# A gated delta-rule layer, two quantized FFNs and local attention on eight cores: reordered scan turn, paired evictions, and work moved across two stage borders

## The edit

A 16384-column buffer (zone) is kept through all stages, and buffers of each stage are laid into it, so that the layer-1 weights wqT and wkT can be loaded in the last turns of the scan. In the scan the centred keys come before the decays, and their scale (rk) is computed between the second and third exponential; VectorE reduces q's squares after it has made kh and kb. In each level the L.P products come after all L.M and L.N products, and ScalarE empties M and N of a level half in one 128x1024 activation where they lie in an even bank and the next one (level 4: both N halves). Gate runs 1 and 2 both stand behind level 4, level 5 comes before O and KU, and the sums stand behind level 4, behind O and at the end of the turn. In cc the eight fold pieces move to the beginning of turn 0, and the first attention tile (scores, softmax, values, normalization, quantization, transposes) runs in the turns 16 and 17 of cc, with its loads before. TensorE now waits at the border only for the instructions of cc to end. td is split over two buffers.

```diff
     gw_t = sb(es, "gw", 16384)
+    zone_t = sb(es, "zone", 16384)
...
-    xnf_t = sb(pa_es, "xnf", NT * 1024)
+    xnf_t = zone_t[:, 0:NT * 1024]
...
-    kr0_t = pair(ps_es, "kraw", 1024)
+    kr0_t = zone_t[:, 0:1024], zone_t[:, 1024:2048]
     vr0_t = pair(ps_es, "vraw", 2048)
-    ga_t = sb(ps_es, "ga", 2048, BF16, 64)
-    gb_t = sb(ps_es, "gb", 2048, BF16, 64)
-    xnb_t = pair(ps_es, "xnb", 1024)
-    gate_t = pair(ps_es, "gate", 2048)
+    ga_t = zone_t[0:64, 2048:4096]
+    gb_t = zone_t[0:64, 4096:6144]
+    xnb_t = zone_t[:, 6144:7168], zone_t[:, 7168:8192]
+    gate_t = zone_t[:, 8192:10240], zone_t[:, 10240:12288]
     gmb_t = pair(ps_es, "gmb", 1024, F32)
     e_t = pair(ps_es, "e", 2048, F32)
...
-    es_t = sb(ps_es, "es", 2048, F32)
+    es_t = zone_t[:, 12288:16384].bitcast(F32)
...
-    ml_t = pair(ps_es, "ml", 1024)
-    nl_t = pair(ps_es, "nl", 1024)
+    mn_t = pair(ps_es, "mn", 2048)
+    ml_t = mn_t[0][:, 0:1024], mn_t[1][:, 0:1024]
+    nl_t = mn_t[0][:, 1024:2048], mn_t[1][:, 1024:2048]
...
+    wqT_t = zone_t[:, 0:8192]
+    wkT_t = zone_t[:, 8192:16384]
...
-            return [(w, l, n, x) for x in (0, 1) for w in LEVEL[n]] if lev else []
-
-        f = [("E", a, i) for i in range(4)] + [("kc", a, i) for i in (0, 1)] if pre else []
+            first = [(w, l, n, x) for x in (0, 1) for w in LEVEL[n] if w != "L.P"]
+            return first + [("L.P", l, n, x) for x in (0, 1) if "L.P" in LEVEL[n]] if lev else []
+
+        f = [("kc", a, i) for i in (0, 1)] + [("E", a, i) for i in range(4)] if pre else []
...
-        f += [("G", a, 1)] if pre else []
         f += [("khT", a), ("kbT", a)] if pre else []
         f += [("U", r, i) for i in range(4)] if rec else []
         f += level(3)
         f += [("KK", a, i) for i in range(4)] if pre else []
         f += level(4)
-        f += [("G", a, 2)] if pre else []
+        f += [("G", a, 1), ("G", a, 2)] if pre else []
+        f += level(5)
         f += [("O", r, i) for i in range(4)] + [("KU", r, i) for i in (0, 1)] if rec else []
-        f += level(5)
         f += [("QK", l, i) for i in range(4)] if lev else []
         f += [("G", a, 3)] if pre else []
         f += [("PT", l), ("X", l, 0), ("X", l, 1)] if lev else []
...
+    def paired(f, g):
+
+        return PLACE[f] % 2 == 0 and PLACE[g] == PLACE[f] + 1
...
+            if l == NT - 1:
+                Y.wait_ge(*stwb.end())
+                Y.wait_ge(*pe("G", NT - 1, 3))
+                Y.dma_start(out=wqT_t, in_=s_wq1t).then_inc(*wcc["wq1t"].done())
+                Y.wait_ge(*ve("M", NT - 1, 3))
+                Y.wait_ge(*st_gate[0].end())
+                Y.wait_ge(*st_gate[1].end())
+                Y.dma_start(out=wkT_t, in_=s_wk1t).then_inc(*wcc["wk1t"].done())
...
-                    T_.wait_ge(*ac("out", "N0", l))
-                else:
+            if n == 0:
+                T_.wait_ge(*ve("M", l, 3))
+                T_.wait_ge(*ac("out", "N0", l))
+            fills = [(w, l, n, x) for x in (0, 1) for w in LEVEL[n] if w != "L.P"]
+            fills += [("L.P", l, n, x) for x in (0, 1) if "L.P" in LEVEL[n]]
+            for f in fills:
+                w, x = f[0], f[3]
+                if n:
                     if n <= 4:
                         T_.wait_ge(*ac("out", "L.M", l, n - 1, x))
                     T_.wait_ge(*ac("out", "L.N", l, n - 1, x))
-                    T_.wait_ge(*(ve("out", "L.P", l, n - 1, x) if n > 1 else ve("P0", l)))
-                for w in LEVEL[n]:
-                    f = (w, l, n, x)
-                    bank_free(T_, *f)
-                    for q in range(8):
-                        hh = 8 * x + q
-                        for b in (0, 1):
-                            ps_, cs = slice(64 * b, 64 * b + 64), hs(hh)
-                            Mb = m_t[ps_, hh * 128 + 64 * b:hh * 128 + 64 * b + 64] if n == 0 else M[ps_, cs]
-                            Nb = N[ps_, cs]
-                            lhsT, rhs = {"L.M": (Nb, Mb), "L.N": (Mb, Nb), "L.P": (Nb, P[ps_, cs])}[w]
-                            mm = T_.matmul(bank(*f)[ps_, hs(q)], lhsT, rhs, start=True, stop=True)
-                    mm.then_inc(*pe.done(*f))
+                    if w == "L.P":
+                        T_.wait_ge(*(ve("out", "L.P", l, n - 1, x) if n > 1 else ve("P0", l)))
+                bank_free(T_, *f)
+                for q in range(8):
+                    hh = 8 * x + q
+                    for b in (0, 1):
+                        ps_, cs = slice(64 * b, 64 * b + 64), hs(hh)
+                        Mb = m_t[ps_, hh * 128 + 64 * b:hh * 128 + 64 * b + 64] if n == 0 else M[ps_, cs]
+                        Nb = N[ps_, cs]
+                        lhsT, rhs = {"L.M": (Nb, Mb), "L.N": (Mb, Nb), "L.P": (Nb, P[ps_, cs])}[w]
+                        mm = T_.matmul(bank(*f)[ps_, hs(q)], lhsT, rhs, start=True, stop=True)
+                mm.then_inc(*pe.done(*f))
 
         def decays(a):
...
             if pre:
-                decays(a)
...
                     mm.then_inc(*pe.done("kc", a, i))
+                decays(a)
...
             if pre:
+                gate(a, 1)
                 gate(a, 2)
+            if lev:
+                level(l, 5)
             if rec:
...
-            for x in (0, 1):
-                for w in LEVEL[n]:
-                    if w != "L.P":
-                        S.wait_ge(*pe(w, l, n, x))
-                        dst = {"L.M": ml_t, "L.N": nl_t}[w][n % 2]
-                        S.activation(dst[:, x * 512:(x + 1) * 512], bank(w, l, n, x),
-                                     AF.Copy).then_inc(*ac.done("out", w, l, n, x))
+            if n == 4:
+                S.wait_ge(*pe("L.N", l, 4, 0))
+                S.wait_ge(*pe("L.N", l, 4, 1))
+                f, g = ("L.N", l, 4, 0), ("L.N", l, 4, 1)
+                if paired(f, g):
+                    o = PLACE[f] % 8 * 512
+                    S.activation(nl_t[0], banks[:, o:o + 1024], AF.Copy).then_inc(*ac.done("out", *f))
+                    ac.mark("out", *g)
+                else:
+                    for x in (0, 1):
+                        S.activation(nl_t[0][:, x * 512:(x + 1) * 512], bank("L.N", l, 4, x),
+                                     AF.Copy).then_inc(*ac.done("out", "L.N", l, 4, x))
+            for x in (0, 1) if n < 4 else ():
+                f, g = ("L.M", l, n, x), ("L.N", l, n, x)
+                cs = slice(x * 512, (x + 1) * 512)
+                if paired(f, g):
+                    o = PLACE[f] % 8 * 512
+                    S.wait_ge(*pe(*g))
+                    S.activation(mn_t[n % 2].rearrange("p (w c) -> p w c", w=2)[:, :, cs],
+                                 banks[:, o:o + 1024].rearrange("p (w c) -> p w c", w=2),
+                                 AF.Copy).then_inc(*ac.done("out", *f))
+                    ac.mark("out", *g)
+                else:
+                    for key, dst in ((f, ml_t), (g, nl_t)):
+                        S.wait_ge(*pe(*key))
+                        S.activation(dst[n % 2][:, cs], bank(*key), AF.Copy).then_inc(*ac.done("out", *key))
 
         def silu(a, n):
             if n == 0 and a >= 2:
...
             r, l, a = s, s + 1, s + 2
             rec, lev, pre = 0 <= r < NT, 0 <= l < NT, 0 <= a < NT
             if pre:
+                for i in (0, 1):
+                    S.wait_ge(*pe("kc", a, i))
+                    if i == 0 and l >= 1:
+                        S.wait_ge(*ve("ssq", l - 1))
+                    S.activation(sq_t[:, i * 512:(i + 1) * 512], bank("kc", a, i),
+                                 AF.Square).then_inc(*ac.done("ksq", a))
                 if a >= 2:
                     S.wait_ge(*ve("out", "QK", a - 2, 3))
                 for i in range(4):
                     S.wait_ge(*pe("E", a, i))
                     S.activation(e_t[a % 2][:, i * 512:(i + 1) * 512], bank("E", a, i),
                                  AF.Exp).then_inc(*ac.done("out", "E", a, i))
+                    if i == 1:
+                        S.wait_ge(*ve("ssk", a))
+                        S.activation(rk_t[a % 2], ssk_t[a % 2], AF.Ln, bias=1e-6).then_inc(*ac.done())
+                        S.wait_ge(*ac.last())
+                        S.activation(rk_t[a % 2], rk_t[a % 2], AF.Exp, scale=-0.5).then_inc(*ac.done("rk", a))
                 ac.mark("e", a)
-                for i in (0, 1):
-                    S.wait_ge(*pe("kc", a, i))
-                    if a >= 2:
-                        S.wait_ge(*ve("ssq", a - 2))
-                    S.activation(sq_t[:, i * 512:(i + 1) * 512], bank("kc", a, i),
-                                 AF.Square).then_inc(*ac.done("ksq", a))
             if lev:
                 level(l, 0)
                 S.wait_ge(*pe("qt", l))
                 S.wait_ge(*(ve("ssk", a) if pre else ve("ssq", l - 1)))
                 S.activation(sq_t, bankb("qt", l), AF.Square).then_inc(*ac.done("out", "qt", l))
             if pre:
-                S.wait_ge(*ve("ssk", a))
```

(201 more changed lines are left out.)

304 lines of the change are left out of this document (127 added, 177 removed).

## The computation

```python
# layer 0, attention half; one core has one b, T=2048, H=16, DK=64, DV=128
x = hidden * rsqrt(mean(hidden**2) + EPS) * norm_w
q, k, v = (causal_conv_silu(x @ w.T, cw) for w, cw in ((q_w, cq), (k_w, ck), (v_w, cv)))
beta = sigmoid(x @ b_w.T);  g = -exp(A_log) * softplus(x @ a_w.T + dt_bias)
k = k - mean(k);  q, k = l2norm(q) * DK**-0.5, l2norm(k)
def step(S, inp):                       # scan over T
    S = S * exp(gt)
    v_new = (vt - einsum('bhk,bhkv->bhv', kt, S)) * bt
    S = S + einsum('bhk,bhv->bhkv', kt, v_new)
    return S, einsum('bhk,bhkv->bhv', qt, S)
o = rmsnorm(o) * o_norm_w * silu(x @ g_w.T)
x = layernorm(hidden + (o @ o_proj_w.T) @ out_proj_w.T)
# layer 0, FFN half: Hadamard, 4-bit rows, ternary weight
x = layernorm(x + quant4(x @ Hadamard) @ ternary(weight).T)
# layer 1, attention half: window 257, blocks of 256
q, k, v = x @ Wq + bq, x @ Wk + bk, x @ Wv + bv
x = layernorm(x + local_attention(q, k, v))
# layer 1, FFN half: 8-bit rows, ternary weights, INNER = 4096
x = layernorm(x + bitlinear(silu(bitlinear(x, w_gate)) * bitlinear(x, w_up), w_down))
```

## The kernel as it stood

| | |
|---|---|
| measured, median of 2 runs | 2581.1 us (2574.34 and 2587.86) |
| the profiled execution's own time | 2566.4 us |
| its span on the slowest core (core 3) | 2564.9 us (other cores 2544.0 to 2561.8) |
| busy over the span: PE, DVE, ACT, POOL | 82%, 55%, 56%, 12% |
| 480 to 1084 us (scan, 604 us): PE, ACT, DVE busy | 487.73, 438.55, 344.35 us; granted clock 0.81 |
| 1150 to 1180 us (cc begins): PE busy, DMA share | 10.48 of 30 us, 0.91; clock 0.55 |
| 1180 to 1205 us: PE busy, DMA share | 12.25 of 25 us, 0.96; clock 0.73 |
| 1270 to 1700 us (cc): PE busy | 392.75 of 430 us, clock 0.97 |
| 1740 to 1780 us (cc ends, at begins): PE busy, DMA share | 9.52 of 40 us, 0.72; clock 0.63 |
| stores of the gate, one a turn, 16 of them | issued from 385.9 to 1085.4 us |
| ScalarE evictions of L.M and L.N, 128x512 (L925) | x128 of 625 ns, x160 of 630 ns |
| ScalarE evictions of 128x1024 f32 from PSUM (L1600) | 1.01 us (x2, 2.0 us) |

### Its profile

How to read it: one execution, slowest core, us unless ns; L and a number is a source line. 1 busy time by engine, 2 the same in 40 slices (tenths; PEclk the granted TensorE clock), 3 DMA queues, 4 the chain that set the end, 5 groups by cost and what they waited for, 6 DMA issues and landing times.

```text
span 2564.9 us, 58069 instructions; the slowest of 8 cores (2544.0 to 2564.9 us)
## 1 busy us (share of the span) xinstructions
PE 2105.1 (82%) x22280; PEld 1264.2 (49%) x22280; DVE 1422.2 (55%) x1893; ACT 1442.1 (56%) x1917; POOL 314.7 (12%) x199
## 2 busy tenths in 40 slices
PE   2699947777778888864899999983899999999997
PEld 2344425555556656653566666652344444444443
DVE  2489965455556556644455555542555555555552
ACT  5567757667767777755477777761333333333331
POOL 0000003113213122301022111210000000000000
PEclk9999978787887788756999999996999999999999
DMA  7931125554653455368366666665112112121011
GB/s 175 190 133 70 71 83 115 145 142 137 172 155 117 130 142 155 121 166 278 125 237 221 210 222 217 198 210 209 50 42 69 55 48 76 42 58 58 25 42 42
DMA packets 223402, 330.26 MB, mean 129 GB/s; under 512 B 146976, under 2 KB 160672, under 8 KB 215200
## 3 DMA queue, kind: packets, MB, share of 16 engines
q1 hardware_dynamic: 202736, 212.18, 27.6%
q0 software_dynamic: 13488, 64.04, 10.3%
q10 hardware_dynamic: 6912, 50.33, 5.8%
HBM read 260.17 MB, written 84.21 MB: 134 GB/s over the span
## 4 chain that ended last, share of the span: by engine, by line
PE 50%; DVE 23%; issue 11%; ACT 9%; DMA 6%; DVEq 0%; SPq 0%; ACTq 0%; POOL 0%; POOLq 0%
PE banks L2020 9%; PE banks L2007 8%; DVE cv_sb L478 7%; PE banks L734 6%; PE banks L1401 5%; PE banks L758 4%; PE banks L1451 2%; PE banks L1479 2%; DMA xt_sb<-xtok 2%; DMA s_q<-post_sb 1%; PE banks L1415 1%; DVE bt_sb L1117 1%; ACT g_sb L2086 1%; PE banks L747 1%; DMA on_sb<-s_o 1%
## 5 line engine op out<-in xcount | busy, mean ns | idle before, releaser
L2007 PE MATMUL banks<-gw_sb,xqT_sb 128*128 128x512 fp8e4 x1024 | 243.8, 381 | 19.4 <-ACT g_sb L2086 18.4
L2007 PE MATMUL banks<-wgu_sb,xqT_sb 128*128 128x512 fp8e4 x1024 | 241.9, 379 | 0.0
L478 DVE SCALAR_TENSOR_TENSOR cv_sb<-pre_sb,convs_sb,cv_sb 128x2048 f32<-128x2048 f32 x96 | 225.7, 2351 | 23.1 <-ACT cv_sb L380 13.4
L2020 PE MATMUL banks<-wqv_sb,hT_sb 128*128 128x512 fp8e4 x1024 | 228.0, 381 | 7.2 <-DMA hT_sb<-h_sb 7.2
L2175 DVE SCALAR_TENSOR_TENSOR h_sb<-banks,xs_sb,g_sb 128x512 bf16<-128x512 f32 x128 | 94.6, 748 | 191.9 <-ACT g_sb L2086 87.9
L2086 ACT ACTIVATE g_sb<-banks,xs_sb 128x512 bf16<-128x512 f32 x128 | 84.8, 686 | 181.5 <-PE banks L2007 139.6
L683 POOL TENSOR_TENSOR es_sb<-e_sb,c_strict_sb 128x2048 f32<-128x2048 f32 x16 | 72.3, 4516 | 795.8 <-ACT e_sb L948 795.8
L2007 PEld LDWEIGHTS banks<-gw_sb,xqT_sb 128*128 128x128 bf16 x1024 | 98.0, 98 | 139.8 <-issue 30.6
L2020 PEld LDWEIGHTS banks<-wqv_sb,hT_sb 128*128 128x128 bf16 x1024 | 100.0, 98 | 126.6 <-issue 10.5
L2007 PEld LDWEIGHTS banks<-wgu_sb,xqT_sb 128*128 128x128 bf16 x1024 | 100.2, 98 | 121.1 <-issue 0.5
L1041 DVE TENSOR_TENSOR pl_sb<-pl_sb,banks 128x512 bf16<-128x512 bf16 x128 | 85.6, 682 | 115.0 <-PE banks L734 114.5
(11 more groups left out here) (286 smaller groups left out, 4259.7 us busy)
## 6 DMA issues: line engine op xcount, KB each, us to landing
wf_sb<-wg ACTq DMA_DIRECT2D x16, 1024.0 KB, 7.8
wf_sb<-wu ACTq DMA_DIRECT2D x16, 1024.0 KB, 5.2
wf_sb<-wd ACTq DMA_DIRECT2D x16, 1024.0 KB, 5.2
wr_sb<-wg SPq DMA_DIRECT2D x32, 512.0 KB, 5.2
wr_sb<-wu SPq DMA_DIRECT2D x32, 512.0 KB, 4.9
wr_sb<-wd SPq DMA_DIRECT2D x32, 512.0 KB, 4.9
xt_sb<-xtok SPq DMA_DIRECT2D x16, 512.0 KB, 6.6
s_v<-post_sb SPq DMA_DIRECT2D x16, 512.0 KB, 2.6
```

The lines of the kernel that those rows point to most:

```text
L478: V.scalar_tensor_tensor(cv, pre[:, i:i + T], convs_t[:, jj * 4 + i:jj * 4 + i + 1], cv, OP.mult, OP.add).then_inc(*ve.done("cv", jj))
L2007: mm = T_.matmul(pb[bank], xqT_t[c % 2][:, k * 128:(k + 1) * 128], t[:, o:o + 512], start=(k == 0), stop=(k == NCH - 1))
L2020: mm = T_.matmul(pb[4 + half], hT_t[:, k * 128:(k + 1) * 128], td_t[:, o:o + 512], start=(k == 0), stop=(k == 31))
```

## Expected

The prediction took TensorE's idle time, not its work, to bound each of three stages; 48 + 24 + 26 = 98 us from 2581 gives 2483, set at 2490 us because overlapping gains seldom come whole, range 2445 to 2545.

## Timing with the edit

Run time went down by 1.2%.

| | before | changed |
|---|---|---|
| median | 2576.88 us (10 runs) | 2553.57 us (11 runs) |
| ratio to before, 95% interval | | 0.9878 [0.9843, 0.9912] |
| profiled execution, span of the slowest core | 2564.9 us | 2552.2 us |

The ratio makes 1.2%, some 31 us of 2577. The medians lie closer together than that, since both counts hold slow runs (some cores at a lower granted clock in the whole run) that the ratio leaves out. The forecast was 2490 us, in a range from 2445 to 2545.

What follows compares the result with a forecast made beforehand.

Steps and rivals of the forecast that it cites:

- The scan: Scan turns: keys brought forward and sums and a gate run moved off ScalarE's way save 3 us a turn, about 48 us.
- The waits for kh and khT: Scan: TensorE's largest named waits, 38.2 and 12.4 us; most of that was counted as won.
- The clock: Scan, 480 to 1084 us: granted clock given as 0.81, TensorE idle 116 of 604 us; no gain assigned to clock.
- The first two turns: Scan: not treated separately; the 3 us a turn was counted over all 16 turns.
- Paired evictions: Scan: 18 evictions of 0.63 us become 9 of about 1.01, 2.2 us less ScalarE; counted nothing to 1 us.
- Start of cc: Beginning of cc: folds fall into TensorE's idle time and two weight loads leave it; 24 of 28 us counted.
- Border to the last stage: From cc's last value projection to at's first gate product, 42.5 us: first tile runs in cc's tail; 26 us counted.

## Looking back

### Why the prediction was wrong

The changed kernel runs at 0.9878 [0.9843, 0.9912] of the kernel before, some 31 us less, where 2490 us, about 90 us less, was forecast. Direction right, size a third of it, and the chance of 0.82 was laid on a gain over 2% that didn't come.

**Main cause.** The reordered scan gave nothing. With the two stage borders as changed and the scan's whole order put back, the kernel took 0.9894 [0.9835, 0.9953] of the time before, the same as with the new order. And the largest reason that the runs found is a load that the new order uncovered. The centred keys now open a turn, but their load stood in its queue behind another load, which waits for the last gate run of the turn before. In the kernel before, 3.6 us of decay products lay between, and TensorE waited once in 16 turns; now it stood idle for 2.25 us at the end of each turn, and in that wait its granted clock fell from 1.00 to 0.50 in a turn looked at, so the keys and decays behind it ran slower (0.31 us for a key product in 83% of the cases, else 0.22). With nothing but that load moved ahead of the queue's wait the kernel took 0.9741 [0.9704, 0.9777], a further 36 us less. A full turn got 1.64 us shorter (47.16 to 45.52), and not by less idle time, which stayed at about 8.1 us, but by products at the higher clock.

**The scan, forecast 3 us a turn, 48 in all.** This is the step that failed: the forecast took TensorE's waits for kh (the scaled keys) and khT (their transpose), 2.5 and 0.8 us a turn, and counted most of them as time won, because the keys come earlier. A full turn gave 0.26 us (47.42 to 47.16), and the stretch from the end of the projections to the end of the scan went from 811.7 to 824.0 us. Its parts:

- *The waits for kh and khT.* The one for khT went; it was not the second largest, as the forecast had it, since TensorE also waited 24.2 us in 15 turns for the inverse (pf), which the reordering hardly touched (idle 0.98 and 0.88 us a turn in its stretch). The one for kh moved: up to level 1 (behind qt and G0) TensorE's idle time fell from 2.74 to 0.23 us, and in the head up to level 0 it rose from 0.01 to 1.89. The ring has eight PSUM banks, the keys' two come first in the new order, and the second half of level 0 takes just these two again, so kh, which empties them, is needed inside level 0 and not, as before, only at level 1. With the load early this wait grew to 3.95 us: all the idle time that one wait gave, the next took. With the old head of a turn (decays first) and all the rest changed, a turn took 46.27 us against 47.16, and the kernel 0.9781 [0.9741, 0.9822]. The forecast counted what the keys' scale rk gains by standing earlier on ScalarE and left out who waits for the banks.
- *The load of the keys* wasn't in the forecast at all, though the order of the queue was in the code: 2.25 us idle a turn.
- *The clock.* The forecast named 0.81 for the scan and counted only idle time. The waits taken out of the middle of a turn were in part paid back by slower products: qt, the first gate run and level 1 lost 2.51 us of idle time and gained 1.43 of busy time at a mean granted clock of 0.73 instead of 0.89.
- *Two instructions put side by side.* kb (kh times beta), a product of two SBUF tensors on VectorE, now starts up to 0.4 us after GpSimd's mask product and takes 5.2 to 5.5 us in each of 16 turns on all eight cores, where its median was 1.42. With the mask product made to wait for kb it took 1.23. That cost the first turn 4.3 us (29.1 against 24.8); in full turns nothing was seen, 47.37 against 47.16 us. In a turn that was read row by row kb ended 1.07 us after the mask product (811.80 against 810.73), close to the 1.23 us that it takes alone, so it was held until then. The Trainium skill, "SBUF — State Buffer", sections "Who interferes with whom" and "Summary: rules for kernel authors", says that a VectorE instruction with two SBUF inputs and a GpSimd instruction that reads SBUF contend, and that the one issued second is fully blocked until the first finishes. The traces agree.
- *The first two turns.* They were treated as two more of the same. They have little other work to hide a wait in, and grew from 20.7 to 29.1 and from 39.1 to 43.4 us, which alone is more than the 3 us that the twelve middle turns gained together. Of the first turn's 8.4 us, 4.3 went with kb's collision and, in another run, 4.0 with the keys' load moved. Against the old order under the same borders, the new one gained some 7 us in turns 3 to 14 and 9 at the scan's end, and lost some 15 in the first two turns and ahead of its first product, which is why the whole comes to nothing.
- *Paired evictions, forecast at 0 to 1 us a turn.* As far as the runs can tell this held: with single evictions the kernel took 0.9828 [0.9772, 0.9884], not to be told from the pairs, and its turns 47.24 us against 47.16. One of 128x1024 takes 1.035 us, as estimated from a neighbouring row (1.01).

**Start of cc, forecast 24 us.** From the end of the scan to the last output product 18.5 us were won (535.9 to 517.4). The folds (14.2 and 14.0 us) left the fuller turns of cc, and the wait for the first normalized tile was filled with them. Not all of it was free: the first output product began 41.5 us after the end of the scan, where it was 24.3. The mechanism was right. But with the old scan order and these borders the scan took 821.8 us against 811.7 before, and most of it in the last turns, where the two weight loads now stand beside others at a DMA share of 1.01 instead of 0.89. The forecast treated these loads as gone from cc and free elsewhere. The runs don't isolate that, and with the new order the scan's end got no longer (102.7 us from the head of the last full turn, 102.6 before, 112.1 with the old order).

**Border to the last stage, forecast 26 us.** The gap from cc's last projection to the first gate product fell by 39.7 us (44.8 to 5.1), and cc's last turns grew by 17.2 us (57.5 to 74.7) with the first attention tile's serial chain in them: 22.5 us net. Right, and near in size.

Together: +0.8 + 12.3 - 18.5 + 17.2 - 39.7 - 0.1 = -28.0 us by these marks, against some 31 by the timed ratio. Of the forecast's three terms two came to 41 of 50 us, and the third, 48, to +12.

### What to carry to other kernels

When work is moved to the front of a turn, follow its inputs back through the queue that loads them, up to what the queue waits for, and count how many microseconds of other work stood between landing and use: here a load that 3.6 us of decay products had covered was worth 36 us of the kernel once they no longer stood in front. Follow its outputs too: in a ring of buffers, who comes first is needed back first. A wait that the profile names is a limit that can move rather than a sum that can be collected, so forecast the new chain to the same point before counting the old wait as gain. And look at the granted clock of what runs behind a wait: here a wait moved to another place with its full length, and the kernel still gained, since other products stood behind it.

### What the runs showed of the hardware

- Two instructions on different engines can block each other: VectorE's 128x1024 bf16 product of two SBUF tensors took 1.23 us alone and 5.20 us when GpSimd's 128x2048 f32 product (4.51 us) began 0.38 us ahead of it, in every one of 16 turns. The one that began first ran at its own pace: in the second turn of the kernel before, on core 3, kb (from 393.53) took 2.60 us behind GpSimd's product kg (392.92 to 395.05), and on core 5, where kb began 0.21 us ahead of kg, kb took 1.33 us and kg 3.12, where it had taken 2.13 on core 3.
- An activation over two neighbouring PSUM banks (128x1024 f32 to bf16, with the result in two separate stretches) took 1.035 us, two of 128x512 in the kernel before 1.26 us: 0.22 us saved for each pair.
- The granted clock between 480 and 1084 us was 0.81 before, 0.84 in the changed kernel and 0.87 with the keys' load moved ahead of the queue's wait, on the slowest core of each, with TensorE idle for 9.1, 8.0 and 8.1 us a turn. So it isn't the idle time alone that sets it; where the waits stand counts. Within a turn it fell in a wait and stayed low for the products behind it: 1.00 before the wait for the keys' load, 0.53 in it and 0.50 over the 4.3 us of keys and decays that followed; with the load moved, 1.00 over keys and decays, 0.54 in the wait for kh and 0.50 behind it. At 0.50 the eight key products took 1.01 us and four of 128x512 1.91, at 1.00 they took 0.61 and 1.03. The whole program's mean over eight cores was 0.919 to 0.921 in all four timed runs with that load moved and 0.902 to 0.911 in the runs of the changed kernel that its ratio rests on, so the difference is the kernel's and not that of one execution.
